# Cross attention with a routed feed-forward: turned weights inside the projection loop, three shared batches ahead of the routed loop

**Profile.** The page is one execution under the profiler, slowest core; times in us unless marked ns, Lnnn a source line. Parts: engine busy times, 40 slices in busy tenths (PEclk is TensorE's granted clock), DMA queues, the critical chain, the costliest instruction groups (busy, mean ns, idle before and its releaser), DMA issues. The chain is left out here.

```text
span 692.2 us, 12409 instructions
## 1 busy us (share of the span) xinstructions
PE 597.3 (86%) x3681; PEld 527.3 (76%) x3682; DVE 518.9 (75%) x1490; ACT 466.1 (67%) x1182; POOL 370.2 (53%) x448
## 2 busy tenths in 40 slices
PE   3779999999999999999999950968986976899974
PEld 2658999999999999999999740856775855788863
DVE  5878998988889888898889860396768134588756
ACT  2658888988898888888888850453444576356531
POOL 5756678656587656686656631456555153000054
PEclk9988999999999999999999995889998568999997
DMA  8855667677667686767676404964581063133225
GB/s 294 215 119 137 161 160 168 153 168 198 168 152 169 153 211 156 167 154 168 152 170 155 120 30 163 370 214 161 202 281 48 1 234 110 40 99 106 77 72 188
DMA packets 57776, 108.41 MB, mean 157 GB/s; under 512 B 7353, under 2 KB 30959, under 8 KB 57455
## 3 DMA queue, kind: packets, MB, share of 16 engines
q1 hardware_dynamic: 56175, 103.43, 54.0%
q0 software_dynamic: 1536, 4.20, 1.8%
HBM read 38.63 MB, written 18.64 MB: 83 GB/s over the span
## 5 line engine op out<-in xcount | busy, mean ns | idle before, releaser
L318 POOL TENSOR_TENSOR sc<-sc,rc 128x128 f32<-128x128 f32 (+3 forms) x256 | 176.7, 723 | 113.3 <-DVE rc L709 113.3
L548 ACT ACTIVATE sc<-sc,nm 128x128 f32<-128x128 f32 (+3 forms) x256 | 140.5, 552 | 0.0
L689 DVE CUSTOM_DVE_ANT_0 sc<-sps,madd 128x512 f32<-128x512 f32 (+3 forms) x256 | 119.5, 486 | 24.6 <-PE sps L434 22.9
L715 DVE TENSOR_TENSOR pl<-tps,ph 128x512 fp32r<-128x512 f32 (+1 forms) x192 | 111.3, 593 | 14.3 <-ACT ph L559 14.0
L434 PE MATMUL sps<-kk,qq 128*128 128x128 f32 (+3 forms) x512 | 106.6, 331 | 2.4 <-DVE mx L689 2.4
L559 ACT ACTIVATE ph<-tps 128x512 fp32r<-128x512 f32 (+1 forms) x192 | 96.5, 520 | 16.6 <-PE tps L449 15.8
L449 PE MATMUL tps<-ident,sc 128*128 128x128 f32 x640 | 95.1, 279 | 7.6 <-DVE pl L715 5.0
L434 PEld LDWEIGHTS sps<-kk,qq 128*128 128x128 f32 x512 | 81.8, 192 | 10.8 <-DVE mx L689 2.8
L449 PEld LDWEIGHTS tps<-ident,sc 128*128 128x128 f32 x640 | 75.2, 143 | 16.3 <-DVE pl L715 7.0
L462 PE MATMUL zps<-ph,vv 128*128 128x512 f32 (+3 forms) x256 | 79.1, 320 | 1.3 <-DVE pl L715 1.3
L462 PE MATMUL zps<-pl,vv 128*128 128x512 f32 (+3 forms) x256 | 73.1, 322 | 0.0
(11 more groups left out here) (178 smaller groups left out, 1454.0 us busy)
## 6 DMA issues: line engine op xcount, KB each, us to landing
kk<-kqt SPq DMA_DIRECT2D x128, 256.0 KB, 4.5
qq<-kqt SPq DMA_DIRECT2D x128, 128.0 KB, 2.4
ww<-in_w SPq DMA_DIRECT2D x18, 512.0 KB, 7.7
zt<-zz SPq DMA_DIRECT2D x32, 256.0 KB, 2.8
zs<-zt SPq DMA_DIRECT2D x8, 1024.0 KB, 6.5
s<-scales SPq DMA_DIRECT2D x1, 3456.0 KB
rows_in<-zero SPq DMA_DIRECT2D x1, 2944.0 KB, 14.6
hb<-rows_in SPq DMA_DIRECT2D x23, 128.0 KB, 2.0
```

The source lines that it names most:

```text
L318: pool.tensor_tensor(e, e, rc[:, n % NSB, i:i + 1].to_broadcast([P, S_W[i]]), ALU.mult).then_inc(s_nrm, 1)
L548: last = act.activation(e, e, ACT.Exp, bias=nm[:, n % NSB, i:i + 1], scale=SCALE, accum_out=rs[:, n % NSB, i:i + 1])
L689: last = dve.tensor_tensor_reduce(out=sc[:, n % NSB, S_OFF[i]:S_OFF[i] + S_W[i]], in0=sps[:, where, col:col + S_W[i]], in1=madd[:, b, S_OF ...
L715: dve.tensor_tensor(pl[:, n % 2, o:o + w], tps[:, (n + m) % 2, 0:w], ph[:, n % 2, o:o + w].bitcast(F32), ALU.subtract).then_inc(s_pl[m], 1)
```

**Timings so far.**

| what | before |
|---|---|
| time, median of 3 (lowest to highest) | 701.39 us (699.93 to 705.12) |
| the profiled execution's own time | 694.12 us |
| its span | 692.2 us |
| PE busy | 597.3 us (86%) |
| DVE busy | 518.9 us (75%) |
| ACT busy | 466.1 us (67%) |
| POOL busy | 370.2 us (53%) |

**Computes.**

```python
x = x + out_projection(z) + b_O                    # 2048 rows of 256
h = layernorm(x) * gamma + beta
q(W) = clip(round(W / s), -1, 1) * s,  s = mean(|W|, last axis)
shared = silu(h @ q(sw1).T) @ q(sw2).T             # 256 -> 512 -> 256
probs = softmax(h @ router_w.T)                    # 8 experts
e, p = argmax(probs), max(probs)
routed = p * (silu(h @ q(ew1[e]).T) @ q(ew2[e]).T)
out = x + shared + routed
```

**Change tried.** Half `t - 2` of the weights is turned round inside the projection loop at tile t, on TensorE and on ScalarE. The logits' psum moves from `bps`, where the transposes of h go, to a bank of `dps`; the transposes no longer wait for the choice. The counting matmuls read bf16 copies of `ones`, `before` and `hot`, which GpSimd makes. Three shared batches (`EARLY = 3`) instead of two run ahead of the routed loop, each with two banks for the first matmul; the size columns go behind the last half. `zs` and `absolute` move to other memory, so that `t1` of the first halves doesn't lie over them.

```diff
-        wo, zs, absolute = over([("wo", [P, HP, D], F32), ("zs", [P, 2, HP, 2 * P], F32), ("absolute", [P, W1], F32)])
+        wo = over([("t1_first", [P, NE - 1, KT, F], F32), ("wo", [P, HP, D], F32)])[1]
...
+        zs, absolute = over([("zs", [P, 2, HP, 2 * P], F32), ("absolute", [P, W1], F32)])
...
+        onesb, beforeb = sb("onesb", [P, P], BF16), sb("beforeb", [P, P], BF16)
...
-        hot = sb("hot", [P, NT, NE])
+        hot = sb("hot", [P, NT, NE], BF16)
...
-        rps = bps[:, :, 0:2 * NE].rearrange("p a (t e) -> p a t e", e=NE)
+        rps = dps[:, 0, 0:QT * NE].rearrange("p (a t e) -> p a t e", a=2, e=NE)
...
-        EARLY = 2
-        SIZED_AFTER = 8
+        EARLY = 3
+        SIZED_AFTER = NHALF
...
-            return j % 2 if b >= EARLY else 0
+            return (aps, bps, bps, dps)[b][:, j % 2, :]
...
                 if p > 1:
                     pe.wait_ge(r_hl, p - 1)
-                    pe.wait_ge(r_e, p // 2)
...
                 b, q = p // 2, p % 2
+                if b and q == 0:
+                    pe.wait_ge(r_e, b)
...
-                    pe.matmul(nps[:, t, :], before[:], hot[:, t, :], start=(t == 0), stop=False, skip_group_check=True)
-                    last = pe.matmul(nps[:, t + 1:, :], ones[:], hot[:, t:t + 1, :].to_broadcast([P, NT - t, NE]), start=False, stop=(t == NT - 1),
+                    pe.matmul(nps[:, t, :], beforeb[:], hot[:, t, :], start=(t == 0), stop=False, skip_group_check=True)
+                    last = pe.matmul(nps[:, t + 1:, :], onesb[:], hot[:, t:t + 1, :].to_broadcast([P, NT - t, NE]), start=False, stop=(t == NT - 1),
...
+                if t % 2 and t >= 5:
+                    logits((t - 5) // 2)
                 if t % 2 and t >= 3:
                     turned((t - 3) // 2)
-                if t % 2 == 0 and t >= 4:
-                    logits((t - 4) // 2)
-                if t in (8, 12):
+                if t in (10, 14):
                     counted(t // 4 - 2)
-            weights(0)
+                if t >= 2:
+                    weights(t - 2)
+            weights(14)
             logits(6)
...
+            shared_in(0, 0)
             turned(7)
+            shared_in(0, 1)
+            weights(15)
+            logits(7)
             counted(2)
...
+            weights(16)
             counted(3)
...
+            shared_in(0, 2)
+            weights(17)
+            shared_in(0, 3)
             size_columns()
...
+            for b in range(EARLY):
+                if b + 1 < EARLY:
+                    shared_in(b + 1, 0)
+                    shared_in(b + 1, 1)
+                for t in range(QT):
+                    shared_out(b, t)
+                if b + 1 < EARLY:
+                    shared_in(b + 1, 2)
+                    shared_in(b + 1, 3)
```

More of the change, by code:

```diff
@@ L1224, in _ @@
                                pattern=[[1, NE], [-1, NE]], channel_multiplier=0).then_inc(r_gp, 1)
+            pool.tensor_copy(onesb[:], ones[:]).then_inc(r_gp, 1)
+            pool.wait_ge(r_gp, 6)
+            pool.tensor_copy(beforeb[:], before[:]).then_inc(r_gp, 1)
             def bias_rows(first, end):
@@ L1347, in shared_in @@
                 i = b * FT + j
-                if i == 0:
+                if b == 0 and j < 2:
                     pe.wait_ge(r_ev, 4)
-                if i > 0:
-                    pe.wait_ge(g_s, i - (b >= EARLY))
+                    pe.wait_ge(r_res, NT - 1 + j)
+                if i > 1:
+                    pe.wait_ge(g_s, i - 1)
                 for g, (kt, v) in enumerate((kt, v) for kt in range(KT) for v in (hsh, hsl)):
-                    last = pe.matmul(dps[:, shared_bank(b, j), :], t1[:, 0, kt, j * P:(j + 1) * P], v[:, b, kt, :], start=(g == 0), stop=(g == 3))
+                    last = pe.matmul(shared_bank(b, j), t1[:, 0, kt, j * P:(j + 1) * P], v[:, b, kt, :], start=(g == 0), stop=(g == 3))
                 last.then_inc(g_f, 1)
@@ L1360, in shared_out @@
                     pe.wait_ge(g_sc, i - 1)
-                if i == 0:
-                    pe.wait_ge(r_res, NT)
                 for g, (j, v) in enumerate((j, v) for j in range(FT) for v in (uh, ul)):
@@ L1377, in _ @@
                     pe.wait_ge(r_id, 16)
+                if t % 2 and t >= 5:
+                    logits((t - 5) // 2)
                 if t % 2 and t >= 3:
                     turned((t - 3) // 2)
-                if t % 2 == 0 and t >= 4:
-                    logits((t - 4) // 2)
-                if t in (8, 12):
+                if t in (10, 14):
                     counted(t // 4 - 2)
-            weights(0)
+                if t >= 2:
+                    weights(t - 2)
+            weights(14)
             logits(6)
-            for k in range(1, 5):
-                weights(k)
+            shared_in(0, 0)
             turned(7)
+            shared_in(0, 1)
+            weights(15)
+            logits(7)
             counted(2)
[L1390 to L1393, removed]
+            weights(16)
             counted(3)
-            shared_in(0, 0)
+            shared_in(0, 2)
+            weights(17)
+            shared_in(0, 3)
             size_columns()
[L1397 to L1414, removed]
+            for b in range(EARLY):
[7 more added lines that the diff above has]
+                    shared_in(b + 1, 3)
             def step(i, block_expert):
@@ L1519, in shared_act @@
                     act.wait_ge(g_l, i - 1)
-                act.activation(uf[:, i % 2], dps[:, shared_bank(b, j), :], ACT.Silu, scale=size[:, j:j + 1]).then_inc(g_s, 1)
+                act.activation(uf[:, i % 2], shared_bank(b, j), ACT.Silu, scale=size[:, j:j + 1]).then_inc(g_s, 1)
                 act.wait_ge(g_s, i + 1)
@@ L1533, in _ @@
                     sizes(t + 3)
+                if t >= 2:
+                    turned(t - 2)
                 if t % 2:
                     signs(t + 1)
[L1536 to L1539, removed]
-            router_exp(2)
[L1541 to L1546, removed]
+                if t in (8, 12):
+                    router_exp(t // 4 - 2)
+            turned(14)
+            shared_act(0, 0)
+            h_high(7)
+            shared_act(0, 1)
+            turned(15)
+            router_exp(2)
+            turned(16)
+            shared_act(0, 2)
+            turned(17)
+            shared_act(0, 3)
             size_columns()
             router_exp(3)
[L1549 to L1562, removed]
+            for b in range(1, EARLY):
+                for j in range(FT):
+                    shared_act(b, j)
             def step(i):
@@ L1701, in _ @@
             dve.tensor_tensor(rows[:, 0, :], rows[:, 0, :], cps[:, 0, 0:D], ALU.add).then_inc(r_bv, 1)
-            dve.wait_ge(r_gp, 6)
+            dve.wait_ge(r_gp, 8)
             sizes(0)
@@ L1707, in _ @@
                     variances(t // 2)
-                if t % 4 == 3 and t > 4:
-                    choice(t // 4 - 1)
+                if t in (8, 12):
+                    choice(t // 4 - 2)
                 sizes(t + 1)
-                ternary(t)
-                if t % 2:
+                if t < NT - 1:
+                    ternary(t)
+                if t % 2 and t < NT - 1:
                     normal(t // 2)
@@ L1715, in _ @@
                     h_low((t - 3) // 2)
-                if t % 4 == 0 and t > 4:
+                if t in (10, 14):
                     chance(t // 4 - 2)
+            normal(7)
+            choice(2)
             sizes(NHALF - 1)
+            ternary(NT - 1)
+            h_low(7)
+            shared_low(0, 0)
             ternary(NHALF - 2)
-            chance(2)
-            h_low(7)
             choice(3)
             ternary(NHALF - 1)
+            shared_low(0, 1)
             dve.wait_ge(r_cnt, B)
@@ L1746, in _ @@
             dve.scalar_tensor_tensor(out=six[:], in0=rest[:], scalar=256.0, in1=two[:, 0:NB - 5], op0=ALU.mult, op1=ALU.add).then_inc(r_slot, 1)
-            for j in range(FT):
-                shared_low(0, j)
+            shared_low(0, 2)
+            shared_low(0, 3)
+            chance(2)
             chance(3)
[L1750 to L1755, removed]
+            for b in range(EARLY):
+                for t in range(QT):
+                    shared_add(b, t)
+                if b + 1 < EARLY:
+                    for j in range(FT):
+                        shared_low(b + 1, j)
             def step(i, block_expert):
@@ L1794, in _ @@
             for j in range(FT):
[L1795 to L1800, removed]
                 shared_low(3, j)
             for t in range(QT):
-                routed_add(QT + t)
-            for t in range(QT):
                 shared_add(3, t)
-            for t in range(2 * QT, NT):
+            for t in range(NT):
                 routed_add(t)
```

**After the run.** The kernel now needs 2.8% less time.

| | before | after |
|---|---|---|
| time, median (lowest to highest) | 700.66 us (697.78 to 705.12) | 681.12 us (680.80 to 681.75) |
| ratio, 95% interval | | 0.9717 (0.9664 to 0.977) |
| the profiled execution's own time | 694.12 us | 681.36 us |
| its span | 692.2 us | 679.4 us |
| PE busy | 597.3 us | 577.9 us (85%) |

The kernel is 2.8% faster: 19.5 us by the medians, 12.8 us by the spans of the two profiled executions. The 6.7 us between the two numbers are the first experiment's matter.

A forecast was written before the change was run, and what follows sets the result against it. It took as limits nearly full TensorE in the projection loop, then a chain to the routed loop, then the gather. Routed loop 7 us earlier (uncertain by 3), about 0 at the end: 695 us, 688 to 703 with 8 in 10.

The forecast's parts named there:

- The projection loop, expected 1 to 3 us longer: Projection loop: some 14 us of turned weights added to 60.73 busy of 73.00, less 2 to 3 us given back.
- Each turned half priced at 1.03 us: Projection loop: 14 or 15 turned weights put in, at 1.03 us each, some 14 us of TensorE work.
- The 14 us that were to go from behind the loop: Behind the projection loop: the turned weights' 14 us go, and the chain to the slots and last scale gets shorter.
- The broadcast's issue, expected near 548: Behind the projection loop: the scales' broadcast issued 10 to 12 us earlier than 559.38, near 548.
- landed by 562: Before the routed loop: the scales' broadcast landed by 562 instead of 574.23, so shared batch 0 finishes near 565.
- 10 to 11 us for each further batch: Before the routed loop: shared batches 1 and 2 take 10 to 11 us each with overlapped ends, against 12.2 us.
- Nothing to be had behind the routed loop: Behind the routed loop: taking a shared batch away saves almost nothing, about 0 at the end.
- the gather still sets the end: End of the kernel: the last gather began at 683.14, batches done about then, so about 0 saved.
- The 7 us: Start of the routed loop: near 587 instead of 594, 7 us less, with the loop's part uncertain by 3.
- Counts in bf16: Projection loop: counts in bf16 and a steadier clock together give back 2 to 3 us.
- The 709 us named for a slower outcome: Whole kernel: about 709 us if the loop stalls and the third batch lies bare; slower by over 1%: 0.15.
- the two terms given for it: Turned weights stalling the loop through two evacuation banks, +8 us; third batch's 12.2 us bare before the routed loop.

The follow-up runs named there:

- the first experiment: The kernel before, profiled once more with no edit: 699.95 us, ratio 1.0007 (0.996 to 1.0053), span 697.3 us.

**Why the prediction was wrong.**

The main cause of the gain: the router's logits and the transposes no longer hold up the projection loop, and the turned weights, which TensorE did one after another behind the loop, run in that loop beside other work. The first alone, in the kernel before, took 12.2 us off (686.70 against 698.86). With the logits freed, turning the weights inside the loop (with the counts in bf16 and the new order behind the loop, but two batches ahead) took another 14.0 us (672.66 against 686.70); what each of these three is worth was not taken apart. The third shared batch ahead then gave 8.5 us back (681.12). In the other direction, the changed kernel with the logits put back took 690.89 us, 9.8 us more. So the logits are worth 9.8 to 12.2 us, and it is not shown that they are the larger part.

The prediction was 695 us, 688 to 703; the kernel takes 681.12. The way was right, faster, but by 0.9% instead of 2.8%.

- **The projection loop, expected 1 to 3 us longer because TensorE was nearly full in it: the step that failed.** The loop's end was read off TensorE's 60.73 busy us of 73.00 plus 14 us of weights. The chain of waits before showed what the busy share hid: VectorE's low half of h, then the logits, then the projection behind them in TensorE's order, then VectorE again, 23.5 us for four tiles, with the transposes waiting for the choice; VectorE's sums waited 18.8 us for the projection in all. That chain was held by the order of TensorE's work and not by its amount. With the logits a pair later and in an own bank those waits shrank to 1.6 us, the chain goes over GpSimd's compare of 4.46 us and VectorE, and the loop ended 5.15 us earlier, or 10.5 us earlier against a second trace of the kernel before. The prediction named the logits, that they no longer hold up the transposes, and gave that no term in its sum. For the weights by themselves its 1 to 3 us were nearly right: with the weights in the loop and the logits put back it ended at 530.94, 3.32 us later than before at the same granted clock; freeing the logits then brought it to 522.47. The Trainium skill, page TensorE: Matmul & The Clock Gate, section "Architectural detail: the array is 16× 32×32, not 1× 128×128", says that TensorE's queue can pull weight loads ahead of running matmuls, a partial reordering. In the trace before no projection's matmul went ahead of logits that waited: the one behind the logits of 475.80 began at 477.16.
- **Each turned half priced at 1.03 us: mis-sized.** That row was of a place where the granted clock was 0.50. In the loop, at 1.00, a half took 0.61 us, and the next matmul began after 0.45. Fourteen halves are 6 to 9 us there, not 14.
- **The 14 us that were to go from behind the loop: mis-sized too.** From the last residual of the loop to the issue of the scales' broadcast it was 31.76 us before and 23.67 after, 8.09 less. Before, only nine of the 18 halves stood ahead of that issue; the other nine came after it, beside the flight of the broadcast and shared batch 0, where TensorE was busy 9.62 of 14.80 us. After, it is busy 1.08 of 12.40 us there, and VectorE waits 12.21 us for the scales.
- **The broadcast's issue, expected near 548 and measured at 546.14: close by luck.** The loop's end was put 6 to 9 us too late and the way behind it 5 to 7 us too short (17 to 19 us in place of 23.67), and the two errors nearly cancel. From there on the steps came out nearly: landed by 562, and VectorE went on at 558.67; 10 to 11 us for each further batch, and the second matmuls of the second and the third batch began 9.3 us apart (568.22 and 577.54). The routed loop was expected 7 us earlier and its first transpose came 10.7 us earlier.
- **Nothing to be had behind the routed loop: nearly right.** From its last result to the end 32.84 us passed before and 30.17 after; with two batches left there, in the changed kernel, 31.7. After the change the last sums wait for the last of 16 gathers, 1.25 us apart; with two batches left there the two batches end about as late as the gathers, so the prediction's "the gather still sets the end" is shown only for the changed kernel. What the prediction did not draw from it is that the third batch ahead is a cost: with two ahead the kernel took 8.5 us less.
- **The base.** The 7 us were read from a trace of a short execution (694.12 us) and taken off a median of 701.39. The kernel before took 693.44 to 703.24 us in 13 runs on one chip, the changed one 680.80 to 681.75 in four. A second trace of the kernel before shows one reason: its loop ran at a granted clock of 0.87 instead of 0.95 from 455 to 528 us, two projections in its chain took 6.50 and 5.14 us instead of about 3.5, and the loop ended 5.33 us later. The four traces with the logits freed had 0.87 to 0.96 there and ended the loop at 520.00 to 522.47. So a part of the gain is that a fall of the clock lengthens the loop less. That this explains all of the spread before was not tried.
- **Counts in bf16:** put back to f32 in the changed kernel the median was 3.4 us higher, loosely, for another chip ran it, and the profiled executions differ by 1.0 us of span; the last count alone took 3.4 us instead of 0.24, and the last halves, the size columns and the broadcast stand behind it.
- **The 709 us named for a slower outcome** can't be worked out from the two terms given for it: 8 us on a median of 701.39 would give it without the batch, and the time of the third batch was already in the main sum.

**What to carry to other kernels.**

TensorE's busy share of 83% in this loop did not say what held it. Follow the chain of waits through one turn. Where the engine stands in it with an instruction that waits for another engine, and the next turn's work is queued behind that, try to shift the waiting work by a turn: here that took 12.2 us off without taking any work away. The freed gaps then take other work up to the engine's own limit. Price moved work at the clock of the place it goes to. Before moving work forward look at whether the place it leaves was in another transfer's shadow: here nine of the 18 halves had come after the issue of the scales' broadcast, beside its flight, and the third shared batch had run beside the gathers.

**What was not expected of the hardware.**

Eight f32 count matmuls with 8 to 32 columns and their 128x128 loads, two matmul records each (x2 in their rows), took 3.4 us behind the loop and the same in bf16 0.24 us, a factor of 14, where 7 was expected from an f32 count in the loop before (1.85 us from 488.36 to 490.21). Both ran at the slow level: the granted clock was 0.50 from 536.44 to 539.82 us with f32 counts and 0.50 from 538.05 to 538.40 with bf16. At a granted 1.00, in the loop, the first count with 8 to 128 columns took 1.85 us in f32 and 0.31 us in bf16 (493.46 to 493.77), a factor of 6. So the f32 count, with its fewer columns, took almost twice as long at half the clock, and the bf16 count took no longer than in the loop; the reason stays open.
